# Down projection of four passes, and of the last three slots, with tokens on the partitions; the opening, the bias and the decay scan rearranged

### What is the reference?

```python
x = x + 0.5 * ffn(layernorm(x))      # x: 4 sequences of 1024 tokens, 128 features, f32
x = x + mixer(layernorm(x))
x = x + 0.5 * ffn(layernorm(x))

def ffn(h):                           # F = 512, 8 experts, the top 2 of each sequence
    probs = softmax(h.mean(axis=1) @ gate_w)
    top_w, top_i = top_k(probs, 2);  top_w = top_w / top_w.sum(-1)
    return sum(w * (gelu(h @ w1[e] + b1[e]) @ w2[e] + b2[e]) for w, e in zip(top_w, top_i))

def mixer(h):                         # rmsnorm, causal conv of 4 taps, silu, three projections
    dt = clip(softplus(dt_raw + dt_bias), 0.001, 2.0)
    L = clip(cumsum(-dt, within chunks of 32 tokens), -20, 0)
    # rotary v times dt, decayed scan within and across chunks, head mix, gate, out projection
    return h + (mixed * sigmoid(gate_raw)) @ out_proj_w
```

### What was edited?

In passes 1 to 4 `down` multiplies with a 128-token block of the hidden tile as the stationary operand and the 128x128 block of w2 as the moving one: 8 matmuls of 128 columns instead of 2 of 512. `y_ps` then holds tokens by features, and VectorE adds it, scaled, to the tokens straight from there, in two halves; `yt`, its transposes and the ScalarE step are gone for these passes. Their output bias is added to the tokens by GpSimd during the pass. The last three slots of pass 7 (61 to 63) do the same into four banks after the turned part of that pass was transposed, and the result is added and stored in four quarters from two queues. At the start the bias of pass 0's gelu comes from a table loaded with the small vectors, VectorE reads the gate logits from PSUM without a copy by ScalarE, and pass 0's split blocks are the last three of each expert instead of the first three. The decay scan is one add-then-min scan with a reset value in each chunk's first place, instead of a multiply-add scan and a separate min. The table `AT` is new throughout; its most telling lines are in the diff.

```diff
+TOKEN_PASSES = (1, 2, 3, 4)
...
-        "y_turn_y": {0: 409, 1: 729, 2: 1069, 3: 1429, 4: 1860, 5: 2046, 6: 2592, 7: 2692},
+        "y_turn_y": {0: 415, 5: 2206, 6: 2446, 7: 2600},
...
-        "y_out": {0: 368, 1: 693, 2: 1013, 3: 1312, 4: 1670, 5: 1993, 6: 2310, 7: 2640},
+        "y_out": {0: 356, 5: 1993, 6: 2310, 7: 2540},
...
+    TAIL = tuple(range(PASSES * SLOTS - 3, PASSES * SLOTS))
+    QUARTERS = 4
...
         def by_parts(slot):
-            return slot % FT < split_of(slot // SLOTS)
+            f, n = slot % FT, split_of(slot // SLOTS)
+            return slot not in TAIL and (f >= FT - n if slot < SLOTS else f < n)
...
+        def store_quarter(engine, i):
+            tiles = slice(i * NT // QUARTERS, (i + 1) * NT // QUARTERS)
+            engine.wait_ge(x_final, i + 1)
+            engine.dma_start(out[B - 1].rearrange("(t p) d -> p t d", p=P)[:, tiles, :],
+                             xt[:, B - 1, tiles, :]).then_inc(out_done, 16)
...
+            def token_bias(q):
...
+                for k in range(TOP):
+                    nc.gpsimd.tensor_scalar(bias_tok[:, k, :], w_sb[:, q % 2, k, B2_ROWS:B2_ROWS + D],
+                                            coef[:, q % 2, k:k + 1], None, ALU.mult).then_inc(bias_step, 1)
...
+                nc.gpsimd.tensor_tensor(xb, xb, bias_tok[:, 0, :].unsqueeze(1).broadcast_to([P, NT, D]),
+                                        ALU.add).then_inc(bias_added, 1)
...
-                if f == 0:
+                if f == 0 and q:
                     act.wait_ge(w2_in[q % 2][k], 16 * (q // 2 + 1))
-                bias = w_sb[:, q % 2, k, B1_AT + f:B1_AT + f + 1]
+                elif f == 0:
+                    act.wait_ge(b1_ready, k + 1)
+                bias = w_sb[:, q % 2, k, B1_AT + f:B1_AT + f + 1] if q else b1_first[:, k, f:f + 1]
...
             def down(slot):
 
+                if slot in TAIL:
+                    return
...
+                if in_tokens(q):
+                    pe.wait_ge(hid_ready, slot + 1)
+                    for i in range(NT):
+                        if t == 0 and in_tokens(q - 1) and i % (NT // 2) == 0:
+                            pe.wait_ge(x_updated, 2 * q - 1 + i // (NT // 2))
+                        cols = slice(i * P, (i + 1) * P)
+                        last = nc.tensor.matmul(y_ps[:, cols], hid[:, slot % HBUF, cols],
+                                                w_sb[:, q % 2, k, W2_AT + f * P:W2_AT + (f + 1) * P],
+                                                start=t == 0 and i % (NT // 2) == 0,
+                                                stop=t == SLOTS - 1 and i % (NT // 2) == NT // 2 - 1)
+                        if t == SLOTS - 1 and i == NT // 2 - 1:
+                            last.then_inc(y_head_done, 1)
+                    last.then_inc(hid_used, 1)
+                    return
...
+            def down_tail():
+
+                pe.wait_ge(yt_ready, turned_passes(PASSES) + 1)
+                pe.wait_ge(w2_scaled, scaled_passes(PASSES))
+                for slot in TAIL:
+                    f = slot % FT
+                    pe.wait_ge(hid_ready, slot + 1)
+                    for i in range(NT):
+                        if slot == TAIL[0] and i == NT // 2:
+                            pe.wait_ge(hid_ready, TAIL[1] + 1)
+                        cols = slice(i * P, (i + 1) * P)
+                        last = nc.tensor.matmul(tail_ps(i), hid[:, slot % HBUF, cols],
+                                                w_sb[:, (PASSES - 1) % 2, TOP - 1, W2_AT + f * P:W2_AT + (f + 1) * P],
+                                                start=slot == TAIL[0] and i % 2 == 0,
+                                                stop=slot == TAIL[-1] and i % 2 == 1)
+                        if slot == TAIL[-1] and (i + 1) % (NT // QUARTERS) == 0:
+                            last.then_inc(tail_up, 1)
...
+                    if in_tokens(q):
+                        dve.wait_ge(bias_added, token_passes(q + 1))
+                        if half == 0:
+                            dve.wait_ge(y_head_done, token_passes(q + 1))
+                        else:
+                            dve.wait_ge(hid_used, SLOTS * (q + 1))
+                        V.scalar_tensor_tensor(xb[:, cols], y_ps[:, cols], coef[:, q % 2, 0:1], xb[:, cols],
+                                               ALU.mult, ALU.add).then_inc(x_updated, 1)
+                        continue
...
-                V.tensor_tensor_scan(decay[:, :], in_chunk[:, :], dt_t[:, :], 0.0,
-                                     ALU.mult, ALU.add).then_inc(decay_sum, 1)
+                V.tensor_tensor_scan(decay[:, :], dt_t[:, :], step_cap[:, :], 0.0,
+                                     ALU.add, ALU.min).then_inc(decay_done, 1)
```

More of the change, by code:

```diff
@@ L67 @@
[L67 to L73, removed]
@@ L95 @@
[L95 removed]
+        "c_proj": {0: 97},
+        "c_split_rest": {0: 112, 1: 157},
+        "c_pre_lo": {0: 240, 1: 388, 2: 395, 3: 411, 4: 416, 5: 486, 6: 494, 7: 536},
+        "c_mixer": {0: 615},
+        "f_stats": {1: 69, 2: 246, 3: 456, 4: 1007, 5: 1373, 6: 1772, 7: 2060},
+        "f_bias": {0: 107, 5: 2029, 6: 2108, 7: 2383},
+        "f_scale_w2": {0: 117, 1: 542, 2: 830, 3: 1147, 4: 1336, 5: 1688, 6: 2032, 7: 2341},
@@ new lines @@
+        "m_normalise": {0: 502, 1: 798, 2: 1127, 3: 1490},
+        "m_clip": {0: 557, 1: 836, 2: 1198, 3: 1546},
[3 rows of a table added]
+        "m_silu": {0: 671, 1: 961, 2: 1326, 3: 1669},
+        "m_silu_lo": {0: 694, 1: 986, 2: 1354, 3: 1736},
+        "m_decay": {0: 741, 1: 1075, 2: 1430, 3: 1792},
+        "m_cos": {0: 768, 1: 1113, 2: 1480, 3: 1839},
+        "m_dstep": {0: 779, 1: 1151, 2: 1533, 3: 1893},
+        "m_sin": {0: 788, 1: 1162, 2: 1466, 3: 1880},
+        "m_u": {0: 818, 1: 1187, 2: 1507, 3: 1905},
@@ new lines @@
+        "m_carry": {0: 845, 1: 1186, 2: 1517, 3: 1889},
+        "m_u2": {0: 847, 1: 1239, 2: 1554, 3: 1925},
+        "m_scan": {0: 914, 1: 1260, 2: 1568, 3: 1963},
+        "m_scan2": {0: 935, 1: 1295, 2: 1587, 3: 1983},
+        "m_gated": {0: 978, 1: 1339, 2: 1653, 3: 2020},
+        "m_add": {0: 995, 1: 1362, 2: 1744, 3: 2042},
+        "s_lo": {1: 172, 2: 214, 3: 227, 5: 277, 6: 375, 7: 400, 40: 1729, 41: 1752, 42: 1760, 44: 1860,
+            45: 1938, 46: 1951, 48: 2012, 49: 2092, 50: 2114, 51: 2156, 52: 2205, 53: 2231, 54: 2260, 55: 2282,
+            56: 2367, 57: 2388, 58: 2426, 59: 2462, 60: 2497},
@@ new lines @@
+        "c_pre_hi": {0: 184, 1: 332, 2: 336, 3: 344, 4: 352, 5: 373, 6: 386, 7: 420},
+        "c_proj_hi": {0: 540},
+        "f_split_w2": {0: 90, 5: 1632, 6: 1986, 7: 2300},
+        "f_turn": {1: 192, 2: 348, 3: 740, 4: 1140, 5: 1490, 6: 1826, 7: 2144},
+        "f_split_w1": {1: 266},
+        "f_tanh": {1: 328, 2: 626, 3: 940, 4: 1250, 5: 1608, 6: 1973, 7: 2152},
+        "m_scale": {0: 530, 1: 780, 2: 1173, 3: 1500},
+        "m_tap": {0: 550, 1: 820, 2: 1186, 3: 1573},
+        "m_residual": {0: 580, 1: 980, 2: 1340, 3: 1616},
@@ new lines @@
+        "m_silu": {0: 613, 1: 900, 2: 1270, 3: 1624},
+        "m_silu_hi": {0: 660, 1: 950, 2: 1300, 3: 1666},
+        "m_dt": {0: 693, 1: 1020, 2: 1380, 3: 1750},
+        "m_swap": {0: 706, 1: 1060, 2: 1420, 3: 1780},
+        "m_decay": {0: 860, 1: 1220, 2: 1510, 3: 1910},
+        "m_gate": {0: 930, 1: 1260, 2: 1586, 3: 1966},
+        "s_hi": {1: 110, 2: 168, 3: 176, 5: 253, 6: 324, 7: 340, 40: 1653, 41: 1730, 42: 1740, 44: 1813,
+            45: 1890, 46: 1900, 48: 1980, 49: 2020, 50: 2060, 51: 2128, 52: 2136, 53: 2213, 54: 2226, 55: 2260,
+            56: 2290, 57: 2340, 58: 2420, 59: 2453, 60: 2466},
@@ L151, in macaron_kernel @@
     POOL_STEPS = 4
-    assert D == P and N == 2 * HALF and PACK == 2 * F + FT + 1
-    H = vecs.shape[1] - 4 - 3
+    TAIL = tuple(range(PASSES * SLOTS - 3, PASSES * SLOTS))
+    QUARTERS = 4
+    assert D == P and N == 2 * HALF and PACK == 2 * F + FT + 1 + D
+    H = vecs.shape[1] - 4 - 3 - E * FT
     DH = D // H
@@ L303, in placed, with in_tokens, turned_passes, token_passes @@
             return [i for i, t in places.items() if t == tick]
+        def in_tokens(q):
+            return q in TOKEN_PASSES
+        def turned_passes(q):
+            return sum(not in_tokens(p) for p in range(q))
+        def token_passes(q):
+            return sum(in_tokens(p) for p in range(q))
         def split_of(q):
@@ L309, in by_parts, with columns_of, scaled_passes @@
         def by_parts(slot):
-            return slot % FT < split_of(slot // SLOTS)
+            f, n = slot % FT, split_of(slot // SLOTS)
+            return slot not in TAIL and (f >= FT - n if slot < SLOTS else f < n)
+        def columns_of(q, k):
+            n = P * sum(by_parts(q * SLOTS + k * FT + f) for f in range(FT))
+            if q:
+                return slice(0, n), slice(n, F)
+            return slice(F - n, F), slice(0, F - n)
+        def scaled_passes(q):
```

(95 more changed lines are left out.)

191 lines of the change are left out of this document (86 added, 105 removed), and 6 rows, old and new, of the table AT.

### What did one profiled run look like?

One profiled execution on the slowest core, in us unless ns is written; L12 is line 12 of the kernel. 1 busy time (PEld: TensorE's weight loads), 2 busy tenths in 40 slices (PEclk: granted clock), 3 DMA queues, 4 the chain that ended last, 5 costly groups with the idle time before them and its releaser, 6 DMA issues.

```text
span 266.8 us, 3674 instructions
## 1 busy us (share of the span) xinstructions
PE 253.0 (95%) x1060; PEld 177.8 (67%) x1060; DVE 225.8 (85%) x561; ACT 213.5 (80%) x260; POOL 53.6 (20%) x69
## 2 busy tenths in 40 slices
PE   7569999999999989999999999999999999999993
PEld 7348785565665746665666666658868688887881
DVE  3679978896899999999899999999999999655462
ACT  1379897567999937997957999789999997989862
POOL 6121302600026000608003056001226011000000
PEclk9999999999999999999999999999999999999998
DMA  6579223457000007000042004200006000580005
GB/s 185 171 244 336 93 81 157 158 217 242 17 0 0 2 0 207 31 1 2 0 143 96 0 2 129 107 0 2 2 14 223 0 2 0 129 266 3 0 4 154
DMA packets 16596, 22.83 MB, mean 86 GB/s; under 512 B 1152, under 2 KB 11648, under 8 KB 16576
## 3 DMA queue, kind: packets, MB, share of 16 engines
q1 hardware_dynamic: 15808, 22.07, 25.7%
q10 hardware_dynamic: 688, 0.27, 0.4%
q0 software_dynamic: 80, 0.26, 0.3%
HBM read 16.31 MB, written 6.29 MB: 85 GB/s over the span
## 4 chain that ended last, share of the span: by engine, by line
PE 81%; DVE 5%; ACT 5%; issue 3%; DMA 2%; POOL 1%; SPq 1%; DVEq 0%; ACTq 0%; POOLq 0%
PE y_ps L790 35%; PE hid_ps L758 29%; PE aux_ps L861 5%; PE aux_ps L814 4%; PE aux_ps L893 3%; PE aux_ps L842 2%; PE aux_ps L882 2%; DMA w_sb<-wpack_dram 1%; DMA xt<-x_dram 1%; DVE xc L1129 1%; DVE late L1229 1%; POOL f_rstd L409 1%; ACT late L645 1%; DVE xt L1098 1%; DVE late L1237 0%
## 5 line engine op out<-in xcount | busy, mean ns | idle before, releaser
L758 PE MATMUL hid_ps<-z_hi,w_parts 128*128 128x512 f32 x256 | 89.8, 433 | 2.1 <-ACT w_parts L518 1.5
L556 ACT ACTIVATE hid<-hid_ps,w_sb 128x1024 f32<-128x1024 f32 x64 | 70.8, 1110 | 8.4 <-PE hid_ps L758 7.2
L790 PE MATMUL y_ps<-hid,w_sb 128*128 128x512 f32 x144 | 68.4, 597 | 0.3
L758 PEld LDWEIGHTS hid_ps<-z_hi,w_parts 128*128 128x128 f32 x256 | 47.3, 188 | 21.8 <-issue 10.9
L1078 DVE TENSOR_TENSOR hid_lo<-hid,hid_hi 128x1024 fp32r<-128x1024 f32 x28 | 34.0, 1221 | 11.1 <-ACT hid_hi L563 11.0
L790 PEld LDWEIGHTS y_ps<-hid,w_sb 128*128 128x128 f32 x144 | 25.9, 189 | 21.5 <-issue 19.3
L758 PE MATMUL hid_ps<-z_lo,w_parts 128*128 128x512 f32 x128 | 39.9, 393 | 0.0
L563 ACT ACTIVATE hid_hi<-hid 128x1024 fp32r<-128x1024 f32 x28 | 29.5, 1058 | 3.1 <-PE y_ps L790 2.7
L758 PEld LDWEIGHTS hid_ps<-z_lo,w_parts 128*128 128x128 f32 x128 | 24.0, 188 | 5.7
L407 POOL TENSOR_SCALAR f_ve<-f_mv 128x8 f32<-128x8 f32 (+1 forms) x9 | 3.0, 337 | 108.0 <-DVE f_mv L957 108.0
L790 PE MATMUL y_ps<-hid_hi,w_hi 128*128 128x512 f32 x56 | 18.3, 408 | 1.2 <-DVE w_lo L1070 1.1
(11 more groups left out here) (129 smaller groups left out, 421.7 us busy)
## 6 DMA issues: line engine op xcount, KB each, us to landing
w_parts<-w_split SPq DMA_DIRECT2D x12, 512.0 KB, 4.3
w_sb<-wpack_dram SPq DMA_DIRECT2D x16, 258.5 KB, 3.8
w_split<-mix_tmp SPq DMA_DIRECT2D x8, 512.0 KB, 2.8
late<-wpack_dram SPq DMA_DIRECT2D x2, 1024.0 KB, 7.1
xt<-x_dram SPq DMA_DIRECT2D x3, 512.0 KB, 8.8
out_dram<-xt SPq DMA_DIRECT2D x3, 512.0 KB, 6.5
rope_sb<-rope_dram SPq DMA_DIRECT2D x1, 1024.0 KB, 9.3
out_dram<-xt SPq DMA_DIRECT2D x2, 256.0 KB, 2.4
```

Source lines behind the costliest of these rows:

```text
L556: nc.scalar.activation(hid[:, slot % HBUF, :], hid_ps[:, slot % 2, :], ACT.Gelu, bias=bias).then_inc(hid_ready, 1)
L758: last = nc.tensor.matmul(hid_ps[:, slot % 2, cols], w, z[:, q % 2, cols], start=first, stop=end)
L790: last = nc.tensor.matmul(y_ps[:, cols], wt, src[:, cols], start=t == 0 and i == 0, stop=t == SLOTS - 1 and end)
```

### How fast was the old version?

| | before |
|---|---|
| median of 3 runs | 269.35 us |
| the profiled execution's own time | 268.6 us |
| its span | 266.8 us |
| granted TensorE clock, mean | 0.996 |
| TensorE matmuls busy | 253.0 us, 95% |
| VectorE busy | 225.8 us, 85% |
| ScalarE busy | 213.5 us, 80% |
| GpSimd busy | 53.6 us, 20% |
| chain that ended last | TensorE 81%, VectorE 5%, ScalarE 5%, issue 3%, DMA 2% |

### What was predicted before the run?

The prediction took TensorE to bound the kernel, 253.0 us of the 266.8 us span. From 269.35 us it took 0.0 for the middle, 2.3 for the opening and 1.0 for the end: 266.0 us, range 262.3 to 269.6.

### Faster or slower?

Change in run time: -1.5%.

| | before | after |
|---|---|---|
| median, beside each other on one chip | 269.29 us (4 runs) | 265.32 us (4 runs, 265.02 to 265.42) |
| ratio | | 0.985, 95% interval 0.983 to 0.987 |
| the profiled execution: time, span | 268.6 us, 266.8 us | 265.4 us, 263.6 us |
| granted clock, mean | 0.996 | 0.987 |
| TensorE / weight loads busy | 253.0 / 177.8 us | 252.1 / 211.9 us |

The account below looks back on a forecast made before the run.

Parts of the forecast that it names:

- the middle: Passes 1 to 4: 32 slots add 4.5 us, four turns (about 3.8) and part of 1.2 us waits go; 0.0 us.
- the opening: Start of the kernel: first down near 18.4, 1.8 us sooner, plus 0.5 us from logits copy and idle slices; saves 2.3 us.
- the end: After the last matmul: saves about 3.0 us of drain, pays 1.4 in matmuls and 0.6 in a wait; 1.0 us.
- TensorE bounds the kernel: Whole kernel: TensorE busy 253.0 of the 266.8 us span, so in passes 1 to 4 only its own work counts.
- the logits' copy and the idle slices: Opening: the copy of the logits and the idle slices around it give 0.5 us more.
- the forecast 1.8: Opening: slot 0 unsplit and gelu not waiting for the transfer let the first down start 1.8 us sooner.
- a wait for the last gelu: End of the kernel: TensorE's wait for the last gelu was to cost 0.6 us.
- Shorter VectorE work in the decay is off the path: Decay scan: its shorter VectorE work was given no gain in the sum.
- The strongest way to the other side: Middle: slots at the full 2.02 us add 9.6 us, the middle loses 5.1 us, giving about 271.1 us; slower 0.17.

### Why was the prediction right, and what in it was wrong?

The forecast was 266.0 us: 0.0 for the middle, 2.3 for the opening and 1.0 for the end. Measured were 265.3 us. The total is close, the parts are not all, and in part it is close by luck: the middle gave about 3 us that the forecast had at nothing, and the opening gave less than forecast.

The main cause of the 4.0 us is the middle of the kernel, from the turn of y in pass 0 to the last up, where TensorE has less work of its own: 205.9 us busy instead of 208.6, and 3.6 us less for like work, while its idle time there went from 2.2 to 2.7 us. For like work this stretch is 3.1 us shorter. Next come the end (1.0 us for like work between the two profiles, 1.3 us against a trace with the old end put back) and the opening (1.2 us when pass 0 stands as before, at a clock of 0.987). The opening's gain does not appear between the two first profiles, because the one after ran its opening at the low clock.

- **TensorE bounds the kernel.** Held as far as the sum goes (252.1 of 263.6 us busy after the change). As a guide to the middle it was too simple: the old decay scan put back, only 2.4 us more on VectorE at 85% busy, cost 5.4 us. The mixer's steps on VectorE, GpSimd and ScalarE form chains in which a slip can stop TensorE, and TensorE's busy share does not show them.
- **A down in the new form costs 1.86 us a slot instead of 1.72, so the middle comes out even.** This step failed by its size. In the chain of waits such a slot takes 1.78 us for its 16 records, in 29 of 32 slots 1.78 or 1.79 us; 1.86 was the length of a single group's weight loads in the out projection, start included. By the ends of successive matmul records the 32 slots of passes 1 to 4 took 57.7 us, and 56.3 us before: 1.4 us more, not 4.5. Four turns went, which had taken 3.7 us together. These two make 2.3 us. The other 1.3 us of TensorE's shorter busy time lie in other records, some of them in the mixer's transposes (4.1 us busy after, 5.2 before), and were not traced to a cause. Shorter waits at the turns are not among it: of the 1.2 us that TensorE had waited for the scaled y, 0.4 us lay in this stretch and 0.8 us in the end.
- **The opening saves 2.3 us, since the first down starts at 18.4 us instead of 20.2.** In part. At the full clock the first down starts at 16.3 us, so the transfer of w2, which had landed at 18.4 before, had landed by then. Four ups and one down are done 2.3 us sooner than before (21.0 against 23.3 us). The 0.5 us that the forecast gave to the logits' copy and the idle slices show at the first up (13.3 us instead of 13.8), and the rest is the forecast 1.8. By the turn of pass 0 only 1.2 us of that are left. The forecast missed that the last slot of pass 0 became a split one directly ahead of the turn, which makes TensorE wait 1.36 us for ScalarE. At the low clock, from 11.6 to 18.5 us, the whole lead is gone (23.2 us), and the start of the first down at 18.6 us meets the forecast of 18.4 by luck. With pass 0 split and ordered as before, at the same clock of 0.987, the kernel took 266.5 us instead of 265.3; but that run lost its 1.2 us later, by a wait of 0.86 us for VectorE and slower transposes, and not at the first down.
- **The end saves 3.0 us of drain, pays 1.4 in matmuls and 0.6 in a wait for the last gelu: 1.0 us.** Right in size for like work (0.98 us), with one term by luck. From the last matmul to the end of the span it is 2.8 us instead of 6.0, which saves 3.2, and the three slots take 5.4 us instead of 4.0. The wait did not come, and the three slots run in six pieces of 0.89 us without a gap. In its place pass 7's turn of 0.87 us now stands ahead of them; before it was part of the drain. With the old end put back the kernel took 266.2 us, 1.3 to 2.1 us more at the nearest clocks; its trace has 1.3 us, of which some 0.3 us are the split of the last slot, which the token form does not need.
- **Shorter VectorE work in the decay is off the path.** Wrong. It was reasoned from where the scan's time appeared in the chain, not from what stood behind it. With the old scan put back the kernel took 270.8 us, 5.4 more. In its trace the ups came 0.9 us later over three of the four scans. Then one of GpSimd's operations on 128x32 numbers took 4.26 us instead of 1.42, ScalarE's exponential and the gelu behind it came late, and TensorE stood for 3.75 us and went on at 1.2 GHz: a down of 1.78 us took 3.79. VectorE had the same four operations in a row at that place in both kernels, and the same stall came with the old form of down and the new scan. So of the 5.4 us only the 0.9 us can be put down to the scan's own length.
- **The strongest way to the other side, slots of 2.02 us.** It did not happen. 2.02 us is what the first slot behind a turn took; one behind a wait took 2.05, one 1.89.

How the middle divides between form, order and scan is not shown by a run, since each alone made the kernel slower. The token form in the old order took 283.6 us, and 286.9 with GpSimd's bias add placed earlier. The old form in the new order took 283.1 us, and 280.5 with its turns placed better. The old scan in the new order took 270.8 us. With the old form in the new order the GpSimd operation took 4.27 us, and a wait of 3.8 us followed, so these runs measure a broken schedule and not the worth of the form. That the form is worth about 2.3 us rests on the lengths of the slots and turns in the two profiles.

The time of the changed kernel also follows the granted clock from run to run: 263.3 us at 1.00, 265.5 and 265.8 us at 0.987 on the same chip. The kernel before took 268.3 to 268.8 us in four runs at 0.996 or 0.997 and 268.9 to 269.4 us in its runs at 0.987 or below, so it loses about 0.5 us. That it has less to lose because its opening waits for transfers anyway is a reading. The clock's part agrees with the Trainium skill, "TensorE: Matmul & The Clock Gate", Part 1, which says that the array's clock is gated to 1.2 GHz after idleness and that how much of a kernel runs cold differs from run to run. The traces show both: 0.50 behind the wait of 3.75 us, and 0.987 to 1.00 for one and the same kernel.

### What carries over to other kernels?

In a kernel whose engines run in a fixed, tightly fitted order, taking one part of a change out need not price it. Undoing the opening or the end here cost 1 to 2 us, about what they had given. Undoing the form or the scan, or putting the form alone into the old kernel, cost 5 to 18 us for parts worth some 1 to 3 us, because one engine's slip made another wait in its own order. In such a case compare the busy and idle time of the bounding engine between two landmarks that both kernels have. Price a change of form from the length of its pieces in a steady row (1.78 us, not the 2.02 of a first one). And look, in the chain of waits, for the small operations that an in-order engine waits for ahead of work that TensorE needs. When runs of one kernel spread, line their times up with their granted clocks before comparing.

### What did the runs show of the hardware?

- GpSimd and VectorE can block each other. A VectorE tensor-by-scalar operation on 128x128 float32 numbers, 0.34 us by itself, took up to 2.55 us while GpSimd's add of 128x1024 numbers (2.34 to 2.39 us) ran. The other way round, a GpSimd operation on 128x32 numbers took 0.31 us with no VectorE operation beside it and 4.26 us under four VectorE operations in a row. Under the same four it took 1.42 us in five other traces, ending 0.2 us after the first of them. The add's own length stayed at 2.34 to 2.41 us. This agrees with the Trainium skill, "GPSIMD Engine Reference", section 8, that the two share their interfaces to the on-chip memory and contend when VectorE runs in a 2-port mode or reads two inputs from it.
- A full float32 product of 128x128 by 1024 takes 1.72 us as two matmuls of 512 columns and 1.78 us as eight of 128 with a fresh stationary block each: 3% more, while the busy time of the weight loads goes from 177.8 to 209.9 us (both kernels at a clock of 0.996 or above).
- A stretch at half the clock costs what TensorE would have done in it. In the opening of the changed kernel it took away the whole lead of 2.3 us at the fourth up, and 2.2 us in the time of the kernel.
